# A separate unit order for each engine in the attention phase of a two-layer transformer kernel

## The chip, the cores and the metric

The kernel runs on one core of a Trainium2 chip. The core has a matrix engine (TensorE, PE in the profile), a vector engine (VectorE, DVE), an activation engine (ScalarE, ACT), a general engine (GpSimd, POOL) and a sequencer that only issues transfers (SyncE, SP). Each engine runs its own instruction list in order, and the lists meet at semaphores. The metric is the device time of one execution in microseconds (us), lower being better.

## The reference

The input is `x` of 8 batches with 256 tokens and 256 features. Four blocks follow, each one a layer norm, the block, and a residual addition:

```
q = rope(h @ W_Q.T); k = rope(h @ W_K.T); v = h @ W_V.T     # 16 query heads, 8 key heads, 16 features each
w = softmax(q k / sqrt(256)); x = x + (w v) @ W_O.T          # block 1, attention
gate = top-2 of sigmoid(h @ gate_w.T) + router_bias          # block 2, routed experts
x = x + sum_e gate_e * W2_e(silu(W1_e h) * W3_e h) + shared(h)
x = x + h + linear attention(h)                              # block 3
x = x + h + ternary feed-forward(h)                          # block 4
```

The change touches the part that computes block 1, the shared expert and the routing of block 2. Blocks 3 and 4 and the routed experts themselves are left as they are.

## The kernel before, in words

There are three phases. Phase A does attention, shared expert and routing, batch by batch; phase M runs the routed experts over tiles of gathered rows; phase B does blocks 3 and 4. The change is in phase A.

Phase A is a pipeline written out by hand. The work of a batch is cut into streams, and a stream into units, one Python generator per stream and engine, in which each `yield` ends a unit. The streams are L (layer norm and its transpose), Q (the projection to q, k, v, rope, and six "stacks" of transposed q and k), F (the first 8 of 16 score blocks and their row maxima), A (the other 8, the transposed maxima, then the exponentials and the product with v), T (division and transpose of the context), W (output projection and the second layer norm) and S (shared expert and routing). In step n the loop of `phase_a` runs L of batch n+1, Q and F of batch n, A of batch n-1, T and W of batch n-2 and S of batch n-3, in the order of the letters of one string, `PATTERN_A`, that all engines share. Where an engine has nothing to do in a slot it has an empty unit. Steps go from -1 to 10, so that step 5, say, has Q of batch 5 and A of batch 4, and the last three steps only drain the pipeline.

The units that matter here, by engine and by the name used below (line numbers are those of the profile):

- TensorE. "Projection 0" and "projection 1" are the two halves of q, k, v (`project`, the matmuls are in L1275 to L1277). "Scores 8" to "scores 15" are the score blocks of A (`scores`, L1371); each writes one of three banks, taken in turn as `FIRST_BANKS` says, and waits until the maxima of the block that had this bank before are taken. "Scores 0" to "scores 7" of F all use one bank. Then come the transposed maxima (L1271, from `nmx`), and eight turns "q0" to "q7" of scores again (L1402), each of which waits for both exponentials of the turn before; q0 also waits on `nm_in`, the arrival of the maxima in a row of `qT`. "Values 0" to "values 3" (L1353) are the products with v. "Up 0" and "up 1" are the shared expert's first matmuls.
- ScalarE. "exp q0" to "exp q7" (L727) are the exponentials, two per turn. `front` copies the transposed h (`ahT_hi`, L656); `project` evicts the projection (`raw`, L666), splits one expert's weights (`we_hi`, L696, work for phase M that rides along), and copies stacks (L675). `attend` begins with the copy `nmT` and then issues the two transfers of the maxima (L716).
- VectorE. `maxima` (L944) takes the row maxima, `stats` (L889 to L893) the layer norm's sums, `tail` the reciprocals and the division (L965, L967), `gated` the shared expert's products (L1057, L1059), `inner_split` its low parts. The routing (`choose`, `one_hot`, `rank`, `place`) is called inside the units of `shared`.
- GpSimd. Rope (L493 to L498), the low parts of the stacks, `rstd` (L488, L490) for both norms, the low part of the expert weights (`we_lo`, L532), and the scatter of row numbers (L578).
- SyncE issues the loads and stores of `x`, `x_mid` and `h_rows` in a loop over the steps (L418 to L429). Its list too is in order: a wait holds whatever is behind it.

## Time and profile before

| what | value |
|---|---|
| median of 3 runs | 677.25 us (675.54 to 681.34) |
| the profiled execution's own time | 683.19 us |
| its span, first to last instruction | 681.4 us |
| TensorE busy | 531.3 us, 78% of the span |
| VectorE busy | 404.9 us, 59% |
| ScalarE busy | 292.4 us, 43% |
| GpSimd busy | 281.8 us, 41% |
| mean granted TensorE clock | 0.894 of full speed |

An engine's busy time counts its computing instructions, not the issuing of transfers, and a busy engine need not be the one that the end waits for. The chain of waits follows the end of the execution back to its start, at each step to whatever ended last; a share in it is a share of the span. Phase A takes about the first 370 us, of which the steps with all streams alive take some 37 us each.

### The profile page before, as it was taken

Reading aid. Unit: us, or ns where it says so; the run is one execution under the profiler, and the core shown is the slowest. Engines: PE = TensorE matmul, PEld = TensorE weight load, DVE = VectorE, ACT = ScalarE, POOL = GpSimd, SP = SyncE. Lnnn points to the kernel's source line nnn. Section 1 sums busy time; section 2 is a strip of 40 time slices with the busy share of each in tenths; the row PEclk is TensorE's granted clock in tenths of the full one; section 3 lists DMA queues with packets and bytes.
Section 4 is the critical chain, followed back from the end, with each engine's and each line's share of the span. In section 5 each row is a group of like instructions: output and inputs, shape, how many; then the busy total and the mean of one; then the engine's idle time right before and its main releaser. Section 6 shows DMA issues by size and latency. Waiting matters only on the chain.

```text
span 681.4 us, 10447 instructions
## 1 busy us (share of the span) xinstructions
PE 531.3 (78%) x3558; PEld 428.2 (63%) x3558; DVE 404.9 (59%) x981; ACT 292.4 (43%) x617; POOL 281.8 (41%) x417
## 2 busy tenths in 40 slices
PE   3365978889888888887775397999906899999976
PEld 2243545656556564756465387989804788888875
DVE  2353364767677585756344364796515788888643
ACT  2404436373636455462511035755502455455432
POOL 3706152462627264540304323343157776654300
PEclk9657778999999899998996687999957999999988
DMA  8600000010100001010100075444351111110000
GB/s 292 246 0 17 1 2 32 1 62 2 48 17 24 25 13 37 1 48 2 47 15 17 21 247 163 113 110 112 98 191 46 35 51 40 38 31 14 16 16 31
DMA packets 31347, 39.56 MB, mean 58 GB/s; under 512 B 9632, under 2 KB 27552, under 8 KB 30400
## 3 DMA queue, kind: packets, MB, share of 16 engines
q1 hardware_dynamic: 26016, 25.31, 11.0%
q0 software_dynamic: 4432, 9.33, 5.3%
q10 hardware_dynamic: 848, 4.26, 1.6%
q8 instruction: 30, 0.49, 0.4%
q14 instruction: 21, 0.17, 0.1%
HBM read 27.25 MB, written 11.51 MB: 57 GB/s over the span
## 4 chain that ended last, share of the span: by engine, by line
PE 57%; DVE 16%; ACT 11%; DMA 5%; POOL 4%; issue 4%; ACTq 1%; SPq 0%; DVEq 0%; POOLq 0%
PE bank_c L1371 5%; DVE nmx L944 4%; PE bank_s L1271 4%; ACT pT L727 4%; PE bank_p L1271 3%; PE bank_c L1353 3%; PE bank_s L1402 3%; PE bank_c L1275 3%; PE bank_c L1276 3%; PE bank_c L1277 3%; PE bank_g L1275 2%; PE bank_c L1652 2%; PE bank_g L1276 2%; PE bank_g L1277 2%; PE bank_c L1653 2%
## 5 line engine op out<-in xcount | busy, mean ns | idle before, releaser
L727 ACT ACTIVATE pT<-bank_s 128x512 f32<-128x512 f32 x128 | 69.5, 595 | 41.5 <-PE bank_s L1402 40.7
L944 DVE TENSOR_REDUCE nmx<-bank_c 128x2 f32<-128x512 f32 x80 | 55.1, 689 | 46.7 <-PE bank_c L1371 40.3
L493 POOL TENSOR_TENSOR rt<-raw,rope_sb 128x384 f32<-128x384 f32 x16 | 16.1, 1004 | 122.6 <-ACT raw L666 109.3
L594 POOL DMA_INDIRECT xt<-h_rows,tb_x x39 | 37.7, 967 | 65.9 <-DMA tb_x<-row_ids 39.1
L1371 PE MATMUL bank_c<-kT,qT 64*128 64x256 f32 x160 | 44.4, 361 | 25.4 <-DVE nmx L944 20.7
L1371 PEld LDWEIGHTS bank_c<-kT,qT 64*128 64x128 f32 x160 | 26.6, 208 | 51.3 <-DVE nmx L944 36.1
L1402 PE MATMUL bank_s<-qT,kT 64*128 64x512 f32 x128 | 38.3, 525 | 9.9 <-ACT pT L727 5.5
L885 DVE TENSOR_TENSOR mh_lo<-bank_s,mh_hi 128x512 fp32r<-128x512 f32 (+1 forms) x42 | 27.3, 651 | 28.8 <-ACT mh_hi L656 20.3
L603 POOL DMA_INDIRECT yg<-y_rows,row x32 | 31.9, 998 | 23.3 <-DMA y_rows<-yt 14.7
L1353 PE MATMUL bank_c<-pT,vv 128*32 128x256 f32 x512 | 38.2, 420 | 1.3 <-ACT pT L727 1.2
L578 POOL DMA_INDIRECT row_ids<-tok,pos x32 | 32.0, 1000 | 9.2 <-issue 8.6
L944 DVE TENSOR_REDUCE nmx<-bank_s 128x2 f32<-128x512 f32 x48 | 30.8, 683 | 4.9 <-PE bank_s L1371 4.9
L1652 PE MATMUL bank_c<-w3q,fT_hi 128*128 128x256 f32 x96 | 26.3, 309 | 7.9 <-DVE fT_lo L885 7.9
L1275 PE MATMUL bank_c<-we_hi,mh_hi 128*128 x78 | 30.7, 394 | 1.6 <-DVE mh_lo L885 1.1
L532 POOL TENSOR_TENSOR we_lo<-we_raw,we_hi 128x1216 fp32r<-128x1216 f32 x8 | 22.2, 2778 | 22.7 <-ACT we_hi L696 22.7
L656 ACT ACTIVATE mh_hi<-bank_s 128x512 fp32r<-128x512 f32 (+1 forms) x42 | 23.8, 567 | 17.0 <-PE bank_s L1271 12.0
L1402 PEld LDWEIGHTS bank_s<-qT,kT 64*128 64x128 f32 x128 | 15.7, 198 | 20.9 <-ACT pT L727 12.5
L1276 PE MATMUL bank_c<-we_lo,mh_hi 128*128 x78 | 26.7, 342 | 0.0
L1277 PE MATMUL bank_c<-we_hi,mh_lo 128*128 x78 | 26.6, 341 | 0.0
L1275 PE MATMUL bank_g<-wa_hi,bhT_hi 128*128 128x360 f32 (+1 forms) x64 | 24.2, 378 | 2.8 <-DVE shd L1059 2.8
L1652 PEld LDWEIGHTS bank_c<-w3q,fT_hi 128*128 128x128 f32 x96 | 20.3, 211 | 9.5 <-ACT qb L843 5.4
L1653 PE MATMUL bank_c<-w3q,fT_lo 128*128 128x256 f32 x96 | 25.7, 302 | 0.0
(303 smaller groups left out, 1769.0 us busy)
## 6 DMA issues: line engine op xcount, KB each, us to landing
y_rows<-yt SPq DMA_DIRECT2D x39, 128.0 KB
we_raw<-in_w_e SPq DMA_DIRECT2D x4, 1216.0 KB, 13.5
xL<-in_x SPq DMA_DIRECT2D x8, 256.0 KB, 2.8
xW<-in_x SPq DMA_DIRECT2D x8, 256.0 KB
h_rows<-hB SPq DMA_DIRECT2D x8, 256.0 KB
x_mid<-xW SPq DMA_DIRECT2D x8, 256.0 KB, 2.1
xB<-x_mid SPq DMA_DIRECT2D x8, 256.0 KB
out_y<-xB SPq DMA_DIRECT2D x8, 256.0 KB, 2.1
```

What stands on the lines that cost most here:

```text
L594: ops.indirect_dma_start(xt[i % 4][:, :], None, h_d[:, :], bass.IndirectOffsetOnAxis(ap=tb_x[:, i:i + 1], axis=0)).then_inc(m_in[i % 4], 16)
L727: ops.activation(probs(a, h, tc), bS[h], ACT.Exp).then_inc(a_exp, 1)
L944: ops.tensor_reduce(dst, first_bank(u).rearrange("p (st n) -> p st n", st=NT), AX.X, ALU.max, negate=True).then_inc(a_max, 1)
L1271: return nc.tensor.transpose(dst, src, ident[:, :])
L1275: nc.tensor.matmul(ps, hi(k), w_hi(k), start=first and k == 0, stop=False)
L1276: nc.tensor.matmul(ps, hi(k), w_lo(k), start=False, stop=False)
L1277: ins = nc.tensor.matmul(ps, lo(k), w_hi(k), start=False, stop=k == kn - 1)
L1353: ins = nc.tensor.matmul(bank_c[32 * j:32 * j + 32, (a % 2) * S:(a % 2 + 1) * S], v_cols(b, tc, 2 * a + h), probs(a, h, tc)[:, g * S:(g + ...
L1371: ins = nc.tensor.matmul(first_bank(u)[:, st * S:(st + 1) * S], qT[r, q0:q0 + P], kT[r, a * S:(a + 1) * S], start=True, stop=True)
L1402: nc.tensor.matmul(bS[h], kT[r, a * S + tc * P:a * S + (tc + 1) * P], qT[r, 2 * a * S:(2 * a + 2) * S], start=True, stop=True).then_inc(a_ ...
L1652: nc.tensor.matmul(y, fT_hi[n // 2][:, a:a + P], w, start=n == 0, stop=False)
L1653: ins = nc.tensor.matmul(y, fT_lo[n // 2][:, a:a + P], w, start=False, stop=n == FCH - 1)
```

## The change

One string per engine takes the place of the shared string: `A_PE`, `A_ACT`, `A_DVE` and `A_POOL` for steps -1 to 7, and four `END_` strings that write out the three draining steps as one list. The empty units go. On TensorE the pairs of scores 8 to 15 become single units, on VectorE the pairs of maxima likewise, the output stream's addition and its sums become two units, and the routing becomes a stream R of its own. The two transfers of the maxima are issued by SyncE, at the head of its step loop, behind a wait on the copy `nmT`; ScalarE gets a wait on `r_eq_r`, of the batch before, ahead of the exponential for the router.

Written out unit by unit, the strings put the instructions in the same order as before, but for these places:

- TensorE, steps with Q and A: projection 1 comes ahead of scores 12 and 13, where it came behind them.
- ScalarE, steps with Q and A: the copy `ahT_hi` comes ahead of exp q1, where it came behind it; the split `we_hi` comes behind exp q2, where it came ahead of it; the transfers are gone.
- VectorE, steps with L and T: the first reciprocal and division of T come ahead of the sums of L, where they came behind them. The routing keeps its place among the other instructions, also in the draining steps.
- GpSimd: no difference.

```diff
@@ -62,7 +62,15 @@
 E_PIECES, E_LOADS = EXPERTS, 4
 
 
-PATTERN_A = "ASQAAQAQLTSAATSQSLTSASALQWAAQQAFAWSFWFAFAQFQFAFF"
+A_PE = "AASQAAQAAAATSATSSTSASALWAAQQAFAFWFAFAQFQFAFF"
+A_ACT = "SQQQLSASQSTALAAQAQQAAWAAQA"
+A_DVE = "AASAAAAAATLSTSRSRLTRSRLWWQFWFWFFQFQFFF"
+A_POOL = "QQQLQSSQWS"
+
+END_PE = "AASAAAAAATSATSSTSASAWAAAAWAAAststsstsswwrrrrrr"
+END_ACT = "SSASSTAAAAAAWAAAsssstwrrrr"
+END_DVE = "AASAAAAAATSTSRSRTRSRWWWWststspsptpspwwwwqqrqqrrrr"
+END_POOL = "SSWSsswsrrr"
...
-        LAGS = {"L": -1, "Q": 0, "F": 0, "A": 1, "T": 2, "W": 2, "S": 3}
-        A_SLOTS = {"L": 3, "Q": 9, "F": 8, "A": 15, "T": 3, "W": 3, "S": 7}
+        LAGS = {"L": -1, "Q": 0, "F": 0, "A": 1, "T": 2, "W": 2, "S": 3, "R": 3}
...
-        def phase_a(*streams):
-            assert {c: PATTERN_A.count(c) for c in A_SLOTS} == A_SLOTS
-            stream = dict(zip(A_SLOTS, streams))
-            for step in range(-1, BATCHES + 3):
-                live = {c: stream[c](step - lag) for c, lag in LAGS.items() if 0 <= step - lag < BATCHES}
-                for c in PATTERN_A:
+        def phase_a(order, end, **streams):
+            for step in range(-1, BATCHES):
+                live = {c: streams[c](step - lag) for c, lag in LAGS.items() if c in streams and 0 <= step - lag < BATCHES}
+                for c in order:
                     if c in live:
                         next(live[c])
+                assert all(next(rest, False) is False for rest in live.values())
+            late = {"A": ("A", LAST), "T": ("T", LAST - 1), "W": ("W", LAST - 1), "S": ("S", LAST - 2),
+                    "t": ("T", LAST), "w": ("W", LAST), "s": ("S", LAST - 1), "r": ("S", LAST),
+                    "R": ("R", LAST - 2), "p": ("R", LAST - 1), "q": ("R", LAST)}
+            live = {c: streams[n](b) for c, (n, b) in late.items() if n in streams}
+            for c in end:
+                next(live[c])
+            assert all(next(rest, False) is False for rest in live.values())
...
@@ -412,6 +425,11 @@
                 sp.dma_start(we_raw[:, c], w_e[:, c]).then_inc(e_in[i], 16)
 
             for step in range(-1, BATCHES + 3):
+                b = step - 1
+                if 0 <= b < BATCHES:
+                    sp.wait_ge(a_nmT, b + 1)
+                    for h in range(2):
+                        sp.dma_start(max_row(h).bitcast(F32), nmT[64 * h:64 * h + 4, :].bitcast(F32)).then_inc(nm_in, 16)
...
@@ -515,8 +533,6 @@
             def front(b):
                 rstd("attn", b)
                 yield
-                yield
-                yield
...
             def shared(b):
-                if b < LAST:
-                    for _ in range(3):
-                        yield
                 pool.wait_ge(r_eq_r, b + 1)
                 n = NT * EXPERTS
                 ops.tensor_tensor(v2(r_m, NT), eq_of(b)[:, 0], eq_of(b)[:, 1], ALU.add).then_inc(r_m_r, 1)
                 c = slice(b * TOPK * n, (b + 1) * TOPK * n)
                 ops.tensor_tensor(w_sel[:, c].rearrange("p (k t e) -> p k t e", k=TOPK, t=NT), eq_of(b), over_k(r_sc), ALU.mult)
-                if b < LAST:
-                    yield
-                    yield
+                yield
                 pool.wait_ge(r_rk, b + 1)
                 ops.tensor_tensor(kte(r_pk), eq_of(b), over_k(r_pf), ALU.mult).then_inc(r_pk_r, 1)
                 yield
...
@@ -680,7 +672,6 @@
                     act.wait_ge(c_in["shared"], 16)
                     ops.activation(wa_hi[:, O_UP:W_A], wa_raw[:, O_UP:W_A], ACT.Copy).then_inc(wa_hi_r, 1)
                 yield
-                yield
                 take(bP[0], aT_hi[:, :], a_ps, b + 1, a_hi)
...
             def attend(b):
-                for _ in range(4):
-                    yield
                 take(bS[0], nmT[:, :], a_nm, b + 1, a_nmT)
-                act.wait_ge(a_nmT, b + 1)
-                for h in range(2):
-                    act.dma_start(max_row(h).bitcast(F32), nmT[64 * h:64 * h + 4, :].bitcast(F32)).then_inc(nm_in, 16)
-                yield
                 yield
                 for q in range(8):
...
@@ -755,17 +731,16 @@
                     if t >= 1:
                         act.wait_ge(o_hid, at(b, NT, t))
                     if b < LAST:
+                        if b >= 1:
+                            act.wait_ge(r_eq_r, b)
                         ops.activation(r_e[:, t * EXPERTS:(t + 1) * EXPERTS], bG[0][:, SHID:GW], ACT.Exp, scale=-1.0)
                     ops.activation(sth[:, :], bG[0][:, 0:SHID], ACT.Tanh, scale=0.5).then_inc(o_th, 1)
                     yield
...
-                yield
-                yield
-                yield
-
-            phase_a(front, project, first, attend, tail, output, shared)
+
+            phase_a(A_ACT, END_ACT, L=front, Q=project, A=attend, T=tail, W=output, S=shared)
...
             def attend(b):
                 for u in range(8, 16):
                     maxima(b, u)
-                    if u % 2:
-                        yield
-                for _ in range(11):
                     yield
...
@@ -976,6 +945,7 @@
                 dve.wait_ge(o_wo, b + 1)
                 ops.tensor_tensor(x[:, :], bG[0], x[:, :], ALU.add).then_inc(o_xm, 1)
                 dve.wait_ge(o_xm, b + 1)
+                yield
                 stats("ffn", x)
                 yield
...
@@ -1068,43 +1038,32 @@
                 ops.tensor_tensor(x[:, :], bG[0], x[:, :], ALU.add).then_inc(o_xs, 1)
 
             def shared(b):
+                for t in range(NT):
+                    gated(b, t)
+                    yield
+                for t in range(NT):
+                    inner_split(b, t)
+                    yield
+                add_shared(b)
+                yield
+
+            def route(b):
                 if b == LAST:
                     dve.wait_ge(r_e_r, 1)
-                    choose(b)
-                    one_hot(b)
-                    gated(b, 0)
-                    yield
-                    rank(b)
-                    place(b)
+                else:
+                    dve.wait_ge(o_th, at(b, NT, NT))
+                choose(b)
+                yield
+                one_hot(b)
+                yield
+                rank(b)
+                yield
+                place(b)
+                if b == LAST:
                     tile_table()
-                    gated(b, 1)
-                    yield
-                    inner_split(b, 0)
-                    yield
-                    inner_split(b, 1)
-                    yield
-                    yield
-                    add_shared(b)
-                    yield
-                    yield
-                    return
-                for t in range(NT):
-                    gated(b, t)
-                    yield
-                inner_split(b, 0)
-                choose(b)
-                yield
-                inner_split(b, 1)
-                one_hot(b)
-                yield
-                yield
-                rank(b)
-                add_shared(b)
-                place(b)
-                yield
-                yield
-
-            phase_a(front, project, first, attend, tail, output, shared)
+                yield
+
+            phase_a(A_DVE, END_DVE, L=front, Q=project, F=first, A=attend, T=tail, W=output, S=shared, R=route)
...
                 pe.wait_ge(a_h, at(b, NT, NT))
                 if b >= 1:
                     pe.wait_ge(a_raw, at(b, NT, 0))
@@ -1317,9 +1274,6 @@
                 if b >= 1:
                     pe.wait_ge(a_ev_dve, 3 * b)
                 two(bP[0], aT_hi, aT_lo, 1, O_QKV, 512, 0, 512).then_inc(a_qkv, 1)
-                yield
-                yield
-                yield
                 yield
                 pe.wait_ge(a_stlo, at(b, NT, 1))
...
                 for u in range(8, 16):
                     scores(b, u)
-                    if u % 2:
-                        yield
+                    yield
                 pe.wait_ge(a_max, at(b, 16, 16))
                 for i in range(4):
                     ins = tr(bS[0][:, i * P:(i + 1) * P], nmx[:, i * P:(i + 1) * P])
                 ins.then_inc(a_nm, 1)
-                yield
                 yield
                 pe.wait_ge(nm_in, 32 * (b + 1))
...
+
+            phase_a(A_PE, END_PE, L=front, Q=project, F=first, A=attend, T=tail, W=output, S=shared)
```

## Rows read from the trace of the kernel before

**Rows 1.** Chain of waits, shares of the span by engine (the profile's page)

```profile
PE 57%; DVE 16%; ACT 11%; DMA 5%; POOL 4%; issue 4%; ACTq 1%; SPq 0%; DVEq 0%; POOLq 0%
```

**Rows 2.** Timeline of TensorE, step 5: start, duration, operation, count, [idle before, releaser]

```profile
202.56 0.50 PE L1371 MATMUL bank_c<-kT,qT 64*128 64x256 f32 x2 [0.54 <-DVE nmx L944]
202.99 0.50 PE L1275 MATMUL bank_p<-wa_hi,ahT_hi 128*128 128x512 f32 x1
...
204.58 0.51 PE L1371 MATMUL bank_s<-kT,qT 64*128 64x256 f32 x4
205.02 0.66 PE L1271 MATMUL bank_c<-ident,uo 128*128 128x128 f32 x4
```

**Rows 3.** Timeline of TensorE, step 5: stack 2, behind the copy of stack 0

```profile
221.63 0.66 PE L1271 MATMUL bank_p<-ident,ks 128*128 128x128 f32 x4 [0.70 <-ACT qT L675]
```

**Rows 4.** Timeline of ScalarE, step 5, around the transfers

```profile
208.74 1.22 ACTq L716 DMA_DIRECT2D qT<-nmT  x2
210.00 0.49 ACT L656 ACTIVATE sT_hi<-bank_g 128x384 fp32r<-128x384 f32 x1 [1.29 <-PE bank_g L1271]
```

**Rows 5.** Timeline of TensorE, step 5: first three transposes of the shared expert

```profile
209.37 0.55 PE L1271 MATMUL bank_g<-ident,shd 128*128 128x128 f32 x3 [0.71 <-DVE shd L1059]
```

**Rows 6.** Timeline of TensorE, step 1

```profile
61.77 0.79 PE L1402 MATMUL bank_s<-qT,kT 64*128 64x512 f32 x2 [3.79 <-DMA qT<-nmT]
...
64.53 1.11 PE L1271 MATMUL bank_p<-ident,hA 128*128 128x128 f32 x4
```

**Rows 7.** Who waited for the transfers of L716, whole execution: us, times

```profile
L716 ACTq DMA_DIRECT2D qT<-nmT x16: 580/581/1183, 58.6 to 321.0; - x16
...
  PE bank_s L1402: 3.8, 1
```

**Rows 8.** Timeline of ScalarE, step 1, transfers

```profile
58.64 1.80 ACTq L716 DMA_DIRECT2D qT<-nmT  x2
```

**Rows 9.** Timeline of SyncE, step 4: one transfer issued

```profile
179.04 0.37 SPq L418 DMA_DIRECT2D x_mid<-xW  x1
```

**Rows 10.** Timeline of VectorE, step 5

```profile
203.62 0.68 DVE L944 TENSOR_REDUCE nmx<-bank_c 128x2 f32<-128x512 f32 x1
...
206.32 0.42 DVE L889 BATCH_NORM_STATS2 attn_st<-xL 128x6 f32<-128x256 f32 x1
...
207.27 0.23 DVE L965 RECIPROCAL rec<-bank_c 128x16 f32<-128x16 f32 x1
...
208.24 0.52 DVE L1057 SCALAR_TENSOR_TENSOR shd<-sth,bank_g 128x352 f32<-128x352 f32 x1 [0.29 <-ACT sth L759]
```

**Rows 11.** Timeline of TensorE, step 2: transpose of the context, ahead of q0

```profile
99.15 1.12 PE L1271 MATMUL bank_c<-ident,cx 128*128 128x128 f32 x4 [0.81 <-DVE cx L967]
```

**Rows 12.** Timeline of ScalarE, step 5, from `we_hi` to exp q3

```profile
216.41 1.24 ACT L696 ACTIVATE we_hi<-we_raw 128x1216 fp32r<-128x1216 f32 x1
218.27 1.09 ACT L727 ACTIVATE pT<-bank_s 128x512 f32<-128x512 f32 x2 [0.62 <-PE bank_s L1402]
220.00 1.09 ACT L727 ACTIVATE pT<-bank_s 128x512 f32<-128x512 f32 x2 [0.65 <-PE bank_s L1402]
```

**Rows 13.** Timeline of ScalarE, step 1, from exp q1 to exp q2

```profile
64.63 1.08 ACT L727 ACTIVATE pT<-bank_s 128x512 f32<-128x512 f32 x2 [0.88 <-PE bank_s L1402]
65.67 0.60 ACT L656 ACTIVATE ahT_hi<-bank_p 128x512 fp32r<-128x512 f32 x1
66.17 1.21 ACT L696 ACTIVATE we_hi<-we_raw 128x1216 fp32r<-128x1216 f32 x1
67.28 1.08 ACT L727 ACTIVATE pT<-bank_s 128x512 f32<-128x512 f32 x2
```

**Rows 14.** Timeline of GpSimd, step 5

```profile
217.73 2.79 POOL L532 TENSOR_TENSOR we_lo<-we_raw,we_hi 128x1216 fp32r<-128x1216 f32 x1 [2.10 <-ACT we_hi L696]
...
220.74 0.70 POOL L490 TENSOR_TENSOR ffn_rs<-ffn_ve,mhalf 128x2 f32<-128x2 f32 x1
```

**Rows 15.** Timeline of VectorE, step 5: first use of that factor

```profile
225.04 0.73 DVE L899 TENSOR_SCALAR hB<-xW,ffn_mv,ffn_rs 128x256 f32<-128x256 f32 x2
```

More of the change, by code:

```diff
@@ L924, in project @@
             def project(b):
-                for _ in range(5):
-                    yield
                 if b >= 1:
@@ L1495, in shared @@
                 yield
-                yield
-            phase_a(front, project, first, attend, tail, output, shared)
+            phase_a(A_PE, END_PE, L=front, Q=project, F=first, A=attend, T=tail, W=output, S=shared)
             pe.wait_ge(m_tab, 1)
```

32 lines of the change are left out of this document (4 added, 28 removed).

## The prediction

> **What bounds the kernel now.** I read the chain of waits first. TensorE holds over half of it, and ScalarE's issuing of transfers has a share of its own, 1% of 681.4 us, some 7 us [rows 1]. That share is what a reader would expect this change to win, so the question is whether the end really hangs on it. A chain names one predecessor at each step; how close the second one comes has to be read from the timeline of a single step. I took step 5, with every stream alive, and followed TensorE, VectorE, ScalarE and GpSimd through it.
>
> No engine bounds such a step throughout. Its first part is TensorE's: projections, scores 10 to 15 and the "up" matmuls, with one stall of 0.54 us ahead of scores 13 [rows 2]. Then comes a relay through the shared expert: tanh on ScalarE, product on VectorE, transposes on TensorE, copy on ScalarE. In its last part exp q2, exp q3 and the copy of stack 0 follow one another on ScalarE, and TensorE idles 0.70 us for that copy ahead of stack 2 [rows 3]. All that the step does later lies behind this stack in TensorE's list. So time added before exp q3 is added to the step, and time saved counts only where no second input is as late.
>
> **The change part by part.** Most of it renames. Drawing both sets of strings out, I find routing at its old place on VectorE and GpSimd's list untouched; a unit is only a place where the generator stops, and costs no instruction. These parts cost 0. The new wait on `r_eq_r` is for the batch before, a whole step back, so also 0. Four moves are left.
>
> *Transfers to SyncE.* ScalarE gets back 1.22 us in each of 8 batches [rows 4]. What is late next? The copy behind them starts at 210.00, and its input, three transposes, is there at 209.37 + 0.55 = 209.92 [rows 5]; the issuing ends at 208.74 + 1.22 = 209.96. So 0.04 us is freed in each batch. The Trainium skill (DMA: Bandwidth & Descriptors, "Issuing engines are not separate DMA queues") says that issuing from another engine saves only the time that the sequencer needs to initiate the transfer. By that rule, taken as a gain, the sum would have 8 x 1.22 = 9.8 us here. I take the timeline's 0.04 us. On SyncE the two transfers stand in front of the stores and loads of their step, which become ready later in it; with SyncE's list waiting on the maxima, nothing due earlier is held, so 0.
>
> Step 1 is different: there TensorE waits 3.79 us for these very transfers [rows 6], the only such wait [rows 7]. Issuing took 1.80 us [rows 8], ending at 60.44, and q0 started 1.33 us later. On SyncE one issue takes 0.37 us for another form [rows 9]. With two of those q0 starts at 58.64 + 0.74 + 1.33 = 60.71, a gain of 1.06 us; at ScalarE's usual 0.58 us each [rows 7] it is 0.64; if the first issue is slow on SyncE also, 0. I take 1.06, whose row is SyncE's own.
>
> *Projection 1 ahead of scores 12.* The stall of 0.54 us goes. Next late: scores 15 need the bank of scores 12, hence the maxima of block 12. Projection 1 takes 204.58 - 202.99 = 1.59 us [rows 2]. The stall begins at 202.56 - 0.54 = 202.02; scores 12, now behind, give 2 x 0.11 us (four matmuls take 205.02 - 204.58), so it starts at 201.8 and ends near 203.4. Then scores 12 land at 203.9 (0.50 us a pair [rows 2]), their maxima at 204.6 (0.68 us [rows 10]), and scores 15 start then. Two matmuls after a stall hold TensorE for 0.43 us (202.56 to 202.99), so the next instruction starts at about 205.0; it now starts at 205.02. The stall has moved from block 13 to block 15. I take 0; the bounds are 0 and -0.54 us in each of steps 3 to 7. In step 2 the same reasoning gives 0.
>
> *First division ahead of the sums on VectorE.* The sums take 207.27 - 206.32 = 0.95 us [rows 10]. With the shared expert alive (steps 3 to 7) both are done before the product at 208.24, which waits 0.29 us for the tanh; the order does not matter: 0. In step 2 there is no shared expert, q0 stands behind the transposed context, and TensorE idles for its division [rows 11]. There up to 0.95 us comes off; I take 0.9.
>
> *`we_hi` behind exp q2, `ahT_hi` ahead of exp q1.* Today `we_hi` fills a gap that TensorE's wait for VectorE leaves before exp q2 (0.62 us idle still remain) [rows 12]. Behind exp q2 the gap is 0.65 us. In a row without waits the copy takes 67.28 - 66.17 = 1.11 us [rows 13], and neighbours overlap by some 0.1, so exp q3 starts 1.11 - 0.65 - 0.1 = 0.36, say 0.37 us later. That goes to the copy of stack 0 and so to stack 2 [rows 3]. The bounds are 0, and 1.24 - 0.65 = 0.59. It holds in steps 2 to 7, six times. `we_lo` on GpSimd waits for it, and starts at about 220.5 and not at 217.73, 2.8 us later, and the layer norm factor behind it with it: ready at 221.44 + 2.8 = 224.2 [rows 14], used at 225.04 [rows 15]; covered by 0.8 us.
>
> The earlier `ahT_hi` is free once the output projection lies between q1 and q2, from step 2 on. In step 1 nothing lies there. Exp q1 would wait for the transposed h, 64.53 + 1.11 = 65.64 [rows 6], plus the copy's 0.5 [rows 13], and start at 66.17 and not at 64.63: 1.54 us. Exp q2 makes up for part of it, having waited for `we_hi`, but q2 and q3 on TensorE, each waiting for the exponentials ahead, move by the whole amount: +1.5, bounds 0 and 1.54.
>
> **The sum.** Step 1: +1.5 - 1.06 = +0.5. Step 2: -0.9 + 0.37 = -0.5. Steps 3 to 7: 5 x (0.37 - 0.04) = +1.65. Step 8: -0.04. Together +1.6 us. Against the profiled execution's 683.19 us (span 681.4 and 1.8 around it) that is 684.8; this execution lies 5.9 us over the median of the runs, and the sum put on the median is 677.25 + 1.6 = 678.9 us, no change that can be told.
>
> **Rivals.**
> A. The issuing really is on the path. For it: the chain names it. Then each of 8 batches gives back 1.22 us, and the rest of the sum stays: 677.25 - 9.8 + 1.6 = 669 us. Against it: the 0.04 us above. The skill's rule by itself points here. Chance 0.12.
> B. Slower: `we_hi` takes the place of a wait in the exponential chain. Were the gap ahead of exp q3 gone when the copy comes there (it decides from a gap under 0.1 us), each of six steps would pay 1.11 us, and step 1 its 1.5 without SyncE's gain: 677.25 + 6.7 + 1.5 = 685.4 us. For it: 0.70 us of idle TensorE right behind. Against: 0.65 us of gap, whose two ends, q2 and q3, move together. Chance 0.08.
> C. The stall on TensorE goes and none comes back: 5 x -0.54 and -0.9, `we_hi` costing what I say: 677.25 - 2.7 - 0.9 + 0.5 + 2.2 = 676.4; with `we_hi` hidden also, 674. For it: four maxima in a row are 2.8 us of VectorE that may start sooner. Chance 0.22.
> D. The change does nothing, since the lists are nearly the same: 677.3 us. Chance 0.13.
>
> **How the numbers follow.** The forecast, 678.9, has 0.45. All bounds at their good end give -5 x 0.58 - 0.95 - 1.06 = -4.9, thus 672.3; all at the bad end 6 x 0.59 + 1.54 = +5.1, thus 682.3. The runs of one kernel lie between 675.54 and 681.34, so I widen both by about 1.5: 671 to 684. A measurement of this kernel tells about 1% from no change, 6.8 us. The forecast, C and D are all within that; a tail on either side goes to the outer cases: faster 0.13, same 0.79, slower 0.08.
>
> **What would show it.** In the changed profile `we_hi` stands between exp q2 and exp q3 with no idle time behind it, and TensorE's idle time ahead of stack 2 grows from 0.70 to about 1.1 us. The stall ahead of scores 13 is gone and one ahead of scores 15 is there. The copy behind the maxima starts no earlier against the transposes than now, although ScalarE has been idle for a microsecond. In step 1 q0 waits about 2.7 us, and exp q1 stands behind `ahT_hi`. I am wrong if the shared expert's copy starts well ahead of where the transposes put it now, if exp q3 keeps its 1.73 us distance from exp q2, or if the steps from exp q2 to exp q2 get shorter by half a microsecond or more.

## The result, and the profile after

The changed kernel takes 682.68 us (median of 20, 678.24 to 685.97), the kernel before 678.09 us beside it (median of 20, 674.93 to 684.13). The ratio is 1.0058, 95% interval 1.0037 to 1.0078: 3.9 us slower, inside the 1% that the prediction called no change. Forecast were 678.9 us and +1.6 us. Taken again on another chip with 12 executions the ratio is 1.0058 again (1.0027 to 1.0089). A ratio leaves out the few executions in a slower state of the chip, so it need not be the quotient of the two medians. A difference of a few us has to be read with care here: single executions of one kernel differ by 6 to 12 us, and most of that goes with the mean granted clock that each shows (the changed kernel took 680.30 us at 0.904 and 689.75 us at 0.885).

The profiled execution of the changed kernel took 683.15 us, 0.5 us over its median, that of before 683.19 us, 5.1 us over its median. So the two traces are equally long although the kernels are not; a difference in time can only be found step by step, and the last row of this table is the first surprise. It gives the distance from one copy of the row maxima to the next (the start of `nmT` on ScalarE), in us, from the timelines:

```
from step   1 to 2  2 to 3  3 to 4  4 to 5  5 to 6  6 to 7  7 to 8
before       38.35   37.48   36.91   37.35   38.10   36.84   36.68
after        34.40   37.27   42.50   36.64   37.04   37.04   36.97
```

From step 5 on, where nothing unusual happens, the period is 37.0 us and was 36.7 to 36.8 (the 38.10 of before has a stretch at half clock in it). That is the predicted loss. Steps 1 and 3 hold changes ten times larger that I did not foresee, and in this pair of traces they nearly cancel. The 4 us of step 1 need not belong to the order: before's trace has TensorE at a mean granted clock of 0.55 from 75 to 90 us, the changed one at 1.00, and the last section shows that the fourteen traces split by the execution that was profiled at least as well as by the order.

The steady loss first. ScalarE in step 6 of the changed kernel (start, duration, operation, count, idle before), to be held against [rows 12]:

```profile
253.66 1.08 ACT L707 ACTIVATE pT<-bank_s 128x512 f32<-128x512 f32 x2
255.94 1.09 ACT L707 ACTIVATE pT<-bank_s 128x512 f32<-128x512 f32 x2 [1.19 <-PE bank_s L1354]
256.91 1.22 ACT L687 ACTIVATE we_hi<-we_raw 128x1216 fp32r<-128x1216 f32 x1
258.02 1.09 ACT L707 ACTIVATE pT<-bank_s 128x512 f32<-128x512 f32 x2
258.97 0.62 ACT L667 ACTIVATE qT<-bank_p 128x512 fp32r<-128x512 f32 x1
```

`we_hi` fills the gap behind exp q2 and overfills it: exp q3 follows exp q2 by 258.02 - 255.94 = 2.08 us, with no idle time before it; it followed by 220.00 - 218.27 = 1.73 us before. Ahead of exp q2 ScalarE now idles 1.19 us where `we_hi` used to stand. TensorE in the same step, two instructions far apart, answering to [rows 2] and [rows 3]:

```profile
242.26 0.50 PE L1325 MATMUL bank_s<-kT,qT 64*128 64x256 f32 x2 [0.55 <-DVE nmx L916]
...
259.64 0.66 PE L1230 MATMUL bank_p<-ident,ks 128*128 128x128 f32 x4 [1.05 <-ACT qT L667]
```

Stack 2 waits 1.05 us for the copy of stack 0 (0.70 before). The stall ahead of scores 13 is gone, and one of the same length, 0.55 us, stands ahead of scores 15 (the first of the two lines).

Now the transfers. The copy of the shared expert, timeline of ScalarE, which stood behind them in [rows 4]:

```profile
245.79 0.60 ACT L648 ACTIVATE nmT<-bank_s 128x512 fp32r<-128x512 f32 x1
247.63 0.49 ACT L648 ACTIVATE sT_hi<-bank_g 128x384 fp32r<-128x384 f32 x1 [1.24 <-PE bank_g L1230]
```

ScalarE is idle for 1.24 us in place of issuing for 1.22 us, and the copy waits for TensorE's transposes as it did. Who waited for the transfers, over the whole execution (engine, operation, count; ns; then us and times), answering to [rows 7]:

```profile
L432 SPq DMA_DIRECT2D qT<-nmT x16: 572/582/770, 58.6 to 321.0; - x16
...
  PE bank_s L1354: 4.4, 2
```

One issue takes 582 ns on SyncE where it took 581 ns on ScalarE; the 0.37 us of [rows 9], for another form, was not the price. In step 1 (timelines of SyncE, TensorE and ScalarE), answering to [rows 6], [rows 8] and [rows 13]:

```profile
58.56 1.41 SPq L432 DMA_DIRECT2D qT<-nmT  x2
```

```profile
61.30 0.79 PE L1354 MATMUL bank_s<-qT,kT 64*128 64x512 f32 x2 [3.40 <-DMA qT<-nmT]
```

```profile
57.94 0.60 ACT L648 ACTIVATE nmT<-bank_s 128x512 fp32r<-128x512 f32 x1 [1.05 <-PE bank_s L1230]
...
65.20 0.60 ACT L648 ACTIVATE ahT_hi<-bank_p 128x512 fp32r<-128x512 f32 x1 [1.93 <-PE bank_p L1230]
65.70 1.08 ACT L707 ACTIVATE pT<-bank_s 128x512 f32<-128x512 f32 x2
67.66 1.09 ACT L707 ACTIVATE pT<-bank_s 128x512 f32<-128x512 f32 x2 [0.88 <-PE bank_s L1354]
68.63 1.22 ACT L687 ACTIVATE we_hi<-we_raw 128x1216 fp32r<-128x1216 f32 x1
70.31 1.09 ACT L707 ACTIVATE pT<-bank_s 128x512 f32<-128x512 f32 x2 [0.46 <-PE bank_s L1354]
```

q0's wait fell from 3.79 to 3.40 us, a gain of 0.39 us and not of 1.06. Exp q1 stands behind `ahT_hi`, as predicted. The second of the two waits for the transfers is new. It stands in step 2, where VectorE's earlier division was to let q0 start 0.9 us sooner. Timeline of TensorE in step 2, before and then in the changed kernel:

```profile
100.20 0.80 PE L1402 MATMUL bank_s<-qT,kT 64*128 64x512 f32 x2
```

```profile
95.45 0.50 PE L1354 MATMUL bank_s<-qT,kT 64*128 64x512 f32 x2 [0.99 <-DMA qT<-nmT]
```

The copy of the maxima starts at 96.37 and at 92.34 us, so q0 follows it by 3.83 us before and by 3.11 us now: 0.72 us are gained, and what q0 waits for is no longer the transposed context but the transfers.

What was not predicted is the end of step 3. VectorE, ScalarE and TensorE of the changed kernel there, a fence for each:

```profile
161.09 0.68 DVE L916 TENSOR_REDUCE nmx<-bank_s 128x2 f32<-128x512 f32 x1
165.08 0.69 DVE L916 TENSOR_REDUCE nmx<-bank_s 128x2 f32<-128x512 f32 x1 [3.31 <-remote]
```

```profile
160.22 0.48 ACT L658 ACTIVATE raw<-bank_p 128x384 f32<-128x384 f32 x1
165.03 0.28 ACT L656 ACTIVATE vv<-bank_p 128x128 f32<-128x128 f32 x1 [4.33 <-remote]
```

```profile
161.64 0.40 PE L1236 MATMUL bank_p<-wa_hi,ahT_lo 128*128 128x512 f32 x1
...
162.31 0.40 PE L1325 MATMUL bank_s<-kT,qT 64*128 64x256 f32 x2
165.82 0.79 PE L1325 MATMUL bank_s<-kT,qT 64*128 64x256 f32 x2 [3.11 <-DVE nmx L916]
```

TensorE's last product of the projection is recorded at 161.64, yet ScalarE, which only needs that product, starts `vv` at 165.03, and VectorE starts its maximum at 165.08. Both are released within 0.05 us, and the releaser is "remote", no instruction of an engine. These three engines stood still for over 3 us and then went on together; TensorE itself waited for VectorE's maximum. A late load of code would be an obvious reason, but no load was under way: the instruction queue's last 16 KB load before the pause begins at 149.5 us and takes 3.4 us, and from 155 to 168 us no transfer of any queue starts. Behind the pause the granted clock is at half. Changed kernel, stretches (us; busy us of PE, PEld, DVE, ACT and POOL with the number of instructions; granted clock, DMA share, GB/s):

```profile
161.00:165.00 4.00, 1.71 (x11) 1.04 (x9) 0.77 (x2) 0.00 (x0) 3.02 (x5) 1.00 0.00 0
165.00:172.00 7.00, 6.18 (x23) 5.88 (x24) 4.24 (x12) 2.01 (x6) 5.22 (x9) 0.52 0.00 0
172.00:176.00 4.00, 3.24 (x26) 2.62 (x24) 3.29 (x9) 2.78 (x6) 1.07 (x2) 0.98 0.03 8
```

### The profile page after: what moved, and what is told of

The parts are those of the page before. It is cut to its first block and busy times, and to the rows that moved or that the text cites. A ratio compares the mean times of both kernels' runs of the same rounds, so it can differ in the third digit from the quotient of the medians.

```text
span 681.3 us, 10454 instructions
## 1 busy us (share of the span) xinstructions
PE 526.5 (77%) x3558; PEld 427.3 (63%) x3558; DVE 405.1 (59%) x981; ACT 292.1 (43%) x617; POOL 281.4 (41%) x417
## 5 line engine op out<-in xcount | busy, mean ns | idle before, releaser
L586 POOL DMA_INDIRECT xt<-h_rows,tb_x x39 | 37.8, 969 | 67.2 <-DMA tb_x<-row_ids 47.6
L1325 PE MATMUL bank_c<-kT,qT 64*128 64x256 f32 x160 | 42.9, 350 | 21.0 <-DVE nmx L916 16.8
L1354 PE MATMUL bank_s<-qT,kT 64*128 64x512 f32 x128 | 36.9, 512 | 12.1 <-ACT pT L707 7.7
L1307 PE MATMUL bank_c<-pT,vv 128*32 128x256 f32 x512 | 36.7, 407 | 1.3 <-ACT pT L707 1.2
```

What stands on the lines that cost most here:

```text
L586: ops.indirect_dma_start(xt[i % 4][:, :], None, h_d[:, :], bass.IndirectOffsetOnAxis(ap=tb_x[:, i:i + 1], axis=0)).then_inc(m_in[i % 4], 16)
L1307: ins = nc.tensor.matmul(bank_c[32 * j:32 * j + 32, (a % 2) * S:(a % 2 + 1) * S], v_cols(b, tc, 2 * a + h), probs(a, h, tc)[:, g * S:(g + ...
L1325: ins = nc.tensor.matmul(first_bank(u)[:, st * S:(st + 1) * S], qT[r, q0:q0 + P], kT[r, a * S:(a + 1) * S], start=True, stop=True)
L1354: nc.tensor.matmul(bS[h], kT[r, a * S + tc * P:a * S + (tc + 1) * P], qT[r, 2 * a * S:(2 * a + 2) * S], start=True, stop=True).then_inc(a_ ...
```

## The experiments

Four parts of the change can be put back separately: ScalarE's order, TensorE's order, VectorE's order, and the engine that issues the transfers. Each expectation below names its own rivals. Ratios are to the kernel before, with runs of it interleaved; "interval" is always 95%. Each kernel has one trace, and its execution is seldom the median one: those of e4, e12, e11 and e10 took 5.7, 5.4, 3.9 and 1.8 us more than the medians of their kernels, those of e5, e6 and e7 4.0, 3.5 and 2.1 us less, the others are within 1.2 us. So only the length of single steps is read from traces.

**e1**: the change itself, beside the other three.

> The changed kernel again, as the yardstick for the three beside it. Ratio to the kernel before near 1.006, as in its 20 runs. In its profile the distance from exp q2 to exp q3 is 2.08 us in the steps with the projection (1.73 before), exp q1 of step 1 stands behind the transposed h, and q0 of step 1 waits about 3.4 us.

Measured: 684.79 us, ratio 1.0058 (1.0027 to 1.0089); steps 5 to 8 at 37.03, 37.01 and 37.02 us, step 3 to 4 42.43. The pause at the end of step 3 repeats (3.25 us on VectorE up to 166.12), and again the instruction load before it, from 150.6 for 3.3 us, had long ended.

**e2**: ScalarE's order put back.

```diff
-A_ACT = "SQQQLSASQSTALAAQAQQAAWAAQA"
+A_ACT = "SQQQLSASQSTAALQAAQQAAWAAQA"
```

> The changed kernel with ScalarE's order as before: exp q1, ahT_hi, we_hi, exp q2. Theory O (ScalarE's order is the loss): six times 0.35 us and some 1.5 us of step 1 come back, 3.6 us, 0.5% against the changed kernel, so a ratio to the kernel before of 1.000 or a little less (the earlier q0 of step 1 and the earlier division of step 2 are left as gains). Theory C (the loss is in code loading or clock, not in the order): no difference to the changed kernel, 1.006. Theory S (the transfers on SyncE are the loss): also 1.006.

Measured: 681.26 us, 0.9987 (0.9956 to 1.0018), periods 36.70, 36.71, 36.63.

**e3**: only `we_hi` back in its place, `ahT_hi` stays where the change put it.

```diff
-A_ACT = "SQQQLSASQSTALAAQAQQAAWAAQA"
+A_ACT = "SQQQLSASQSTALAQAAQQAAWAAQA"
```

> The changed kernel with we_hi back between exp q1 and exp q2, and ahT_hi left ahead of exp q1. Theory O splits in two: we_hi is 6 x 0.35 = 2.1 us of the loss, ahT_hi in step 1 the other 1.5 us. In step 1 we_hi then again delays exp q2, so part of the 1.5 us may be counted there. Ratio to the kernel before about 1.002. If the whole loss is we_hi's, 1.000; if it is step 1's, 1.004.

Measured: 681.21 us, 1.0003 (0.9972 to 1.0034), periods 36.63, 36.67, 36.62. Its ScalarE in step 6:

```profile
252.76 1.08 ACT L707 ACTIVATE pT<-bank_s 128x512 f32<-128x512 f32 x2
253.71 1.23 ACT L687 ACTIVATE we_hi<-we_raw 128x1216 fp32r<-128x1216 f32 x1
255.03 1.09 ACT L707 ACTIVATE pT<-bank_s 128x512 f32<-128x512 f32 x2
256.75 1.09 ACT L707 ACTIVATE pT<-bank_s 128x512 f32<-128x512 f32 x2 [0.64 <-PE bank_s L1354]
```

With `we_hi` ahead of exp q2 the distance of the two exps is 1.72 us and the gap of 0.64 us is back. The period falls by 0.38 us (e1 against e3, mean of three), what exp q3 was late (2.08 - 1.72 = 0.36 us): shown, and within 0.02 us the predicted amount. Of the three outcomes that I named by the ratio, 1.000, the one where all of the loss is `we_hi`'s, came nearest, but the interval holds 1.002 too.

**e4**: all four parts put back, written in the new strings.

```diff
-A_PE = "AASQAAQAAAATSATSSTSASALWAAQQAFAFWFAFAQFQFAFF"
-A_ACT = "SQQQLSASQSTALAAQAQQAAWAAQA"
-A_DVE = "AASAAAAAATLSTSRSRLTRSRLWWQFWFWFFQFQFFF"
+A_PE = "AASQAAAAQAATSATSSTSASALWAAQQAFAFWFAFAQFQFAFF"
+A_ACT = "SQQQLSASQSTAALQAAQQAAWAAQA"
+A_DVE = "AASAAAAAALTSTSRSRLTRSRLWWQFWFWFFQFQFFF"
...
+                act.wait_ge(a_nmT, b + 1)
+                for h in range(2):
+                    act.dma_start(max_row(h).bitcast(F32), nmT[64 * h:64 * h + 4, :].bitcast(F32)).then_inc(nm_in, 16)
```

(The five lines that issued them in SyncE's loop are taken out.)

> The changed kernel's text (streams, routing by itself, one string per engine) with strings that give every engine its order of before, and the transfers issued by ScalarE. Instruction for instruction this is the kernel before, but for the wait on r_eq_r. All theories of the order: 1.000. If writing routing as a stream of its own, or the added wait, costs something, it shows here as more than 1.002.

Measured: 679.31 us, 0.9973 (0.9945 to 1.0002). But for the added wait on `r_eq_r`, every engine's list of operations is here the same, in the same order, as in the kernel before, so this is also the measure of the measurement: two kernels with equal lists came out 0.27% apart, 1.8 us. A single pair of ratios that differ by 0.3% says little, and I lean on effects that more than one pair shows.

**e5**: ScalarE's and TensorE's orders back (`A_PE` as in e4).

> ScalarE's order is the old one here (as in e2), and TensorE's too: projection 1 stands behind scores 12 again. SyncE's transfers and VectorE's order stay those of the change. Theory M (moved stall): TensorE's order is worth nothing in steps 3 to 7, so the period from one copy of the row maxima to the next stays at 36.65 us (e2: 36.70, 36.71, 36.63), and the wait ahead of the scores moves back from block 15 to block 13. Theory W (the place of the projection does shorten the wait): the period gets longer by up to 0.54 us, 37.2. On the two unusual stretches, theory P (TensorE's order carries them): the distance of the row maxima of step 3 and step 4 falls from 42.5 to 37 us, and that of step 1 and step 2 rises from 34.4 to 38.4, which gives back nothing in the sum (4.0 against 5.5, about -1.5 us). If TensorE's order does not carry them they stay at 34.4 and 42.5. Ratio: 0.998 by M, 1.003 by W.

Measured: 678.18 us, 0.9983 (0.9956 to 1.0011). Periods 36.71, 36.72 and 36.59, as in e2, so by theory M the order of projection 1 is worth nothing in a steady step. From step 3 to 4 37.06 us, where e2 has 42.58. The same place in its trace, ScalarE and VectorE:

```profile
163.72 0.28 ACT L656 ACTIVATE vv<-bank_p 128x128 f32<-128x128 f32 x1 [3.94 <-PE bank_p L1236]
```

```profile
163.65 0.69 DVE L916 TENSOR_REDUCE nmx<-bank_c 128x2 f32<-128x512 f32 x1 [2.20 <-PE bank_s L1325]
```

The releaser is a matmul again, although the instruction load before it took much longer (from 148.6 for 11.4 us). But from step 1 to 2 it took 33.92 us, not the 38.4 of before: half of theory P fails, TensorE's order alone does not make the gain there.

**e6**: ScalarE's order back, and the transfers issued on ScalarE (the last three added lines of e4, and the ones for them on SyncE left out).

> ScalarE's order is the old one (as in e2), and ScalarE issues the two transfers of the row maxima again, right behind their copy. Theory N (not on the path): the two issues, 1.2 us together, end before VectorE's and TensorE's next results are there, so steps 3 to 7 stay within 0.1 us of e2's 36.65; step 1 loses 0.4 to 1.1 us, since there q0's exp waits for the transfers. Theory I (on the path): each step gets longer by up to 1.2 us, seven steps, 8 us, ratio about 1.010. On the two unusual stretches, theory T (SyncE's transfers carry them): the maxima of steps 3 and 4 come 37 us apart instead of 42.5, those of steps 1 and 2 38.4 instead of 34.4. Otherwise they stay. Ratio 0.999 to 1.001 by N.

Measured: 683.90 us, 1.0069 (1.0031 to 1.0108), periods 36.77, 36.76, 36.63 against e2's 36.70, 36.71, 36.63: at most 0.07 us each, near the 0.04 predicted. Step 1, timeline of ScalarE:

```profile
58.12 0.60 ACT L643 ACTIVATE nmT<-bank_s 128x512 fp32r<-128x512 f32 x1 [0.82 <-PE bank_s L1228]
58.75 1.80 ACTq L695 DMA_DIRECT2D qT<-nmT  x2
...
69.39 1.09 ACT L705 ACTIVATE pT<-bank_s 128x512 f32<-128x512 f32 x2 [0.94 <-PE bank_s L1352]
```

Exp q3 starts 69.39 - 58.12 = 11.27 us behind the copy of the maxima, in e2 10.88 us: SyncE's gain in step 1 is 0.39 us, twice measured now. The trace thus has 0.9 us in all for the transfers, and the ratios of e2 and e6 differ by 0.82%, 5.6 us: theory N holds in the steps and misses in the ratio. No stretch of the trace holds the rest; e11 was made for it. Theory T falls: steps 3 to 4 took 40.88 us and steps 1 to 2 34.25 us, neither 37 nor 38.4.

**e7**: ScalarE's and VectorE's orders back (`A_DVE` as in e4).

> ScalarE's order is the old one (as in e2), and VectorE divides the attention outputs of a batch after the sums of the next, as before the change. Theory Z (hidden): nothing in steps 3 to 7 (36.65 us each), at most 0.9 us lost in step 2, ratio 0.998 to 1.000. Theory V (the first division lets the output projection start earlier): up to 0.7 us lost in each of five steps, ratio 1.004. On the unusual stretches, theory D (VectorE's order carries them): steps 3 to 4 in 37 us instead of 42.5 and steps 1 to 2 in 38.4 instead of 34.4; otherwise as in e2.

Measured: 682.66 us, 1.0026 (0.9988 to 1.0064), periods 36.70, 36.76 and 36.61 us: nothing in the steady steps, theory Z there. The ratio is above Z's 0.998 to 1.000, though its interval holds both Z's and theory V's 1.004. In step 2 q0 starts 3.82 us behind the copy of the maxima again, against 3.12 us in e2, so the earlier division is worth 0.70 us there. The unusual stretches stay (32.40 and 41.83 us), so theory D falls.

**e8**: routing taken off the path. VectorE's order and the other lists are changed so that the experts are chosen and ranked after the attention output is out; TensorE's ranking is a stream of its own.

```diff
-A_PE = "AASQAAQAAAATSATSSTSASALWAAQQAFAFWFAFAQFQFAFF"
+A_PE = "AASQAAQAAAATSATSSTSASALWARAQQAFAFWFAFAQFQFAFF"
...
-A_DVE = "AASAAAAAATLSTSRSRLTRSRLWWQFWFWFFQFQFFF"
+A_DVE = "AASAAAAAATLSTSSLTSRRLWWRRQFWFWFFQFQFFF"
...
                 ins.then_inc(o_dn, 1)
+                yield
+
+            def route(b):
                 if b < LAST:
                     rank(b)
                 yield
...
```

(`A_ACT` is the one of e2, and the `END_` strings of TensorE, VectorE and GpSimd move the routing of the draining steps likewise.)

> Goes further than the change: the routing stream is taken out of the stretch between the row maxima and the sums. VectorE chooses the experts behind the sums and the transposed-add work, and ranks and places behind the statistics; TensorE's ranking matmuls are a stream of their own, behind q2's values. ScalarE's order is the old one (as in e2). Theory R (VectorE's routing lies on the path of the steps): about 1.1 us off each of steps 3 to 7 (period 35.5 instead of 36.65), and a little off the draining steps, in all 6 to 8 us off e2, ratio about 0.988. Theory H (the stretch is set by TensorE and ScalarE, and routing is hidden beside them): the period stays at 36.6, ratio 0.998. A third outcome, theory L: routing finishes later than GpSimd's scatter and the shared expert want it, so that the draining steps get longer by 2 to 4 us and the gain is eaten up.

Measured: 678.45 us, 0.9980 (0.9951 to 1.0010). From step 4 on 35.32, 35.57 and 35.58 us, then 37.00: theory R in the steady steps. VectorE of e2 and then of e8, from the first `sT_lo` to `oT_lo`:

```profile
284.23 0.56 DVE L860 TENSOR_TENSOR sT_lo<-bank_g,sT_hi 128x384 fp32r<-128x384 f32 x1 [0.54 <-ACT sT_hi L648]
284.70 0.16 DVE L996 TENSOR_SCALAR r_sc<-r_e 128x16 f32<-128x16 f32 x1
...
287.37 0.68 DVE L860 TENSOR_TENSOR oT_lo<-bank_c,oT_hi 128x512 fp32r<-128x512 f32 x1
```

```profile
279.31 0.56 DVE L860 TENSOR_TENSOR sT_lo<-bank_g,sT_hi 128x384 fp32r<-128x384 f32 x1 [0.54 <-ACT sT_hi L648]
280.51 0.56 DVE L860 TENSOR_TENSOR sT_lo<-bank_g,sT_hi 128x384 fp32r<-128x384 f32 x1 [0.64 <-ACT sT_hi L648]
281.00 0.69 DVE L860 TENSOR_TENSOR oT_lo<-bank_c,oT_hi 128x512 fp32r<-128x512 f32 x1
```

`oT_lo` comes 1.69 us behind the first `sT_lo` instead of 3.14 us, and the step is 1.1 us shorter. In the time there is less of it than in the trace: from the maxima of step 1 to those of step 8 e8 takes 255.07 us and e2 258.50, but the ratio moved by 0.07% alone, far from theory R's 0.988 and equal to theory H's 0.998. The mean granted clock went down with it: 0.892 over e8's executions, against 0.897 for before beside them and 0.898 in e2.

**e9**: the change, with TensorE's order alone back.

> The change as it is, with TensorE's order alone put back: projection 1 behind scores 12. Theory K (TensorE's order brings its code fetch at the end of step 3 into collision, as e2 against e5 suggests): the row maxima of steps 3 and 4 come 37 us apart instead of 42.5, the later periods stay at 37.0, and the ratio is 1.5 to 3 us under that of the change, 1.002 to 1.004. Theory A (what e2 and e5 differ by is the phase of one execution): the ratio stays at 1.006, and the stretch keeps its 42 us in this trace.

Measured: 681.29 us, 1.0011 (0.9978 to 1.0045), 0.47% under the change. Steps 3 to 4 and 4 to 5 take 39.26 and 39.00 us. They are shorter than 42.50 and 36.64 together by 0.9 us, not by 5: a pause of 3.90 us is in this trace too, here VectorE and then ScalarE:

```profile
163.83 0.69 DVE L916 TENSOR_REDUCE nmx<-bank_c 128x2 f32<-128x512 f32 x1 [3.90 <-remote]
163.91 0.28 ACT L656 ACTIVATE vv<-bank_p 128x128 f32<-128x128 f32 x1 [5.63 <-remote]
```

So TensorE's old order doesn't keep the pause away by itself; theory K holds in the ratio, and only in part in the trace. Its reason, a fetch of code in collision, is not borne out: the instruction load before the pause ran from 147.0 for 3.2 us, and the pause is from 159.9 to 163.8.

**e10**: the change with `ahT_hi` alone back, so that `we_hi` alone is late.

```diff
-A_ACT = "SQQQLSASQSTALAAQAQQAAWAAQA"
+A_ACT = "SQQQLSASQSTAALAQAQQAAWAAQA"
```

> The change with ahT_hi of step 1 back ahead of the exps' old place, so that of ScalarE's order only the weights' copy we_hi stays behind exp q2. With e1 and e2 it splits ScalarE's share (0.71 per cent, 4.8 us by the ratios, interval about 3 us either way). Theory W (we_hi costs 0.37 us in each of six steps): periods 37.0 as in the change, 2.2 us over e2, and step 1 as short as in e2; ratio 1.002. Theory H (ahT_hi in step 1 carries it): periods 36.65, ratio 0.999.

Measured: 685.33 us, 1.0075 (1.0044 to 1.0106), periods 37.00, 37.02, 37.04: theory W in the steps. Its ratio of 1.002 lies under the interval, and step 1 was not as short as in e2 (37.80 us to the next maxima against 32.39), with TensorE at a mean granted clock of 0.54 from 75 to 90 us. In step 1, timeline of ScalarE:

```profile
57.98 0.60 ACT L648 ACTIVATE nmT<-bank_s 128x512 fp32r<-128x512 f32 x1 [0.85 <-PE bank_s L1230]
...
68.81 1.09 ACT L707 ACTIVATE pT<-bank_s 128x512 f32<-128x512 f32 x2 [0.46 <-PE bank_s L1354]
```

10.83 us from the maxima to exp q3, and 70.31 - 57.94 = 12.37 us in the changed kernel: `ahT_hi` ahead of exp q1 costs 1.54 us in step 1.

**e11**: all orders back, transfers on SyncE.

> All three orders as before the change (as in e4), and only the transfers of the row maxima on SyncE. Theory N (they were hidden on ScalarE, but for step 1): 0.4 us under e4, ratio 0.997. Theory G (e6's 0.82 per cent over e2 is the price of the issues on ScalarE): the ratio falls by 0.5 to 0.8 per cent under e4, to 0.991. Theory P (that a move pays depends on where the other streams stand, so e6 doesn't carry over): ratio 0.996 to 1.000, with the distance of the maxima of steps 1 and 2 at 34 instead of 38.4.

Measured: 682.04 us, 1.0010 (0.9979 to 1.0042). Theory G falls: against e4 the move makes the kernel slower by 0.37% (the two intervals overlap), with periods of 36.70, 36.70, 36.65. Theory N's 0.997 is missed as well. Together with e6 that is -0.82% once and +0.37% once for the same edit, the transfers moved to SyncE. Steps 1 to 2 took 37.99 us, so theory P's 34 falls too, although its ratio holds. The kernels with TensorE's or VectorE's new order took 32.4 to 35.3 us there, but for e10 (37.80) and e12 below (37.97); before, e4 and e11, with neither, took 38.

**e12**: e8 with TensorE's old order.

```diff
-A_PE = "AASQAAQAAAATSATSSTSASALWARAQQAFAFWFAFAQFQFAFF"
+A_PE = "AASQAAAAQAATSATSSTSASALWARAQQAFAFWFAFAQFQFAFF"
```

> The best of the parts: routing off the path as in e8, ScalarE's order old, TensorE's projection 1 behind scores 12 as in e5, transfers on SyncE, VectorE's division first. Theory R (the parts add up): e8's periods of 35.5 us in steps 4 to 7 and e5's 37 us from step 3 to 4, span about 668, ratio 0.992 to 0.995. Theory C (what is gained in TensorE's idle time is given back in its clock, as e8's mean granted clock of 0.892 against e2's 0.898 hints): ratio 0.997 with periods of 35.5.

Measured: 675.99 us, 0.9909 (0.9876 to 0.9942), the fastest kernel of the study, faster than before and than the change by more than the intervals. Steps 5 to 7 take 35.57 and 35.55 us. Theory R's 0.992 to 0.995 lies mostly inside the interval, although the trace has a pause of 4.59 us on VectorE at the end of step 3 too (38.39 us from step 3 to 4, not 37). Theory C's 0.997 lies outside it.

## Why the prediction was right, and where it was not

Put as pairs that differ in one part, the ratios give, in per cent of the time (half of the interval in brackets):

```
part, as in the change            pairs                    mean           predicted
ScalarE's order                   e1-e2 +0.71 e9-e5 +0.28  +0.50 (0.31)   +3.7 us
TensorE's order                   e2-e5 +0.04 e1-e9 +0.47
                                  e8-e12 +0.71             +0.41 (0.25)    0
VectorE's order                   e2-e7 -0.39 e5-e11 -0.27 -0.33 (0.32)   -0.9 us
transfers on SyncE                e2-e6 -0.82 e11-e4 +0.37 -0.23 (0.33)   -1.3 us
```

One per cent is 6.8 us, so the means are +3.4, +2.8, -2.2 and -1.5 us, +2.5 in all, and the change measured +3.9. The scatter inside the last row is larger than its interval, and e4 missed 1 by 0.27%: to each mean belongs another us or two that the interval does not count.

Part of this scatter goes with the clock. Within the executions of one kernel 0.01 of mean granted clock goes with 3.7 us (slope over all 265 executions whose clock is recorded, correlation -0.81; least clear in e8). By this slope one can estimate what each pair would give at equal clock: ScalarE's order +3.9 and +2.7 us, TensorE's +0.7, +2.0 and +1.8, VectorE's -0.8 and -0.6, the transfers -2.7 and +0.9, each to within 1.5 us. The means are then +3.3, +1.5, -0.7 and -0.9 us, nearer to the forecast, and add up to +3.2; the change itself, e1 against before, stays at +4.0, as its clock was equal. This estimate leaves out whatever an order does to the clock, and no run here separates that from chance.

*`we_hi` behind exp q2* was right: +0.37 us a step forecast, 0.35 us by the exps' distance and 0.38 us by the period (e1 against e3), six times. The times give it more, 0.55% (e1-e3) and, across two chips, 0.88% (e10-e2), than the 2.2 us that six steps make. Much of the rest goes with the clock: e10's executions have a mean of 0.892, before's beside them 0.898, e2's 0.898; at equal clock the two pairs give 3.0 and 2.6 us. `we_lo` behind it stayed covered, as said. Rival B falls: a gap was there.

*`ahT_hi` ahead of exp q1*: forecast +1.5, shown 1.54 us in step 1. But the pairs e3-e2 (+0.16%) and e1-e10 (-0.17%) show no loss in the whole. That the next steps take it back is not shown: at equal clock the two pairs are +0.9 and +1.4 us, each to within 1.5.

*Transfers to SyncE.* Right that nothing hangs on them in a steady step (0.04 us said, at most 0.07 shown), and rival A falls with its 9.8 us: at 582 ns on SyncE against 581 ns on ScalarE, the sequencer's time was moved, and it was time in which ScalarE had nothing to do. The rule of the Trainium skill that I weighed it against (DMA: Bandwidth & Descriptors, "Issuing engines are not separate DMA queues") counts what the issuing engine gets back; the trace agrees that the engine gets it back, as 1.24 us of idle time. Rival A's own sum was off: 677.25 - 9.8 + 1.6 counts the transfers twice, and without my -1.3 for them it gives 670.4 us. The term of step 1 was mis-sized: I took 1.06 us from a row for another form on SyncE, and it was 0.39, between my bounds. The other row at hand, ScalarE's 580 ns for this very form, would have said 0.64. What is gained is just that the slow first pair took 1.41 us on SyncE and 1.80 us on ScalarE; later ones take as long on either.

*Projection 1 ahead of scores 12.* The mechanism was right in the steady steps, stall 13 gone and stall 15 there at 0.55 us, and e2 and e5 agree in the period within 0.04 us. Rival C falls. This is nevertheless the term of the prediction that was most off in size: I priced it at 0 from one clean step, and three pairs have it at +0.41%, +2.8 us (1.1 to 4.5), or +1.5 us (0.6 to 2.4) at equal clock. Either would be the largest part of the missing 2.3 us. Where it may come from is the end of step 3: from the maxima of step 3 to those of step 5, before, e4, e5 and e11 take 74.2 to 75.3 us, and the eight kernels with TensorE's new order 77.0 to 79.3. The two others with the old order (e9 78.3, e12 76.4) do not separate so well. The pause with the "remote" release is in all eight traces with the new order (2.87 to 5.00 us on VectorE) and in three of the six with the old one (2.92 in e11, 3.90 in e9, 4.59 in e12; none in before, e4 and e5). With one trace of each kernel, chance can't be told from order here: e5's execution, without a pause, was 4.0 us under its median. The pause does not come from a load of code in any way that the traces show: in nine of the eleven the instruction load before it had ended when it began, and before, e4 and e5 had loads of 9.6 to 11.4 us and no pause. Its cause stays open. What the orders do differ in is what TensorE has left to do in it, here VectorE's pause in the changed kernel and then in e9:

```profile
161.80:165.10 3.30, 0.91 (x8) 0.53 (x6) 0.02 (x1) 0.07 (x1) 2.23 (x5) 1.00 0.00 0
```

```profile
159.90:163.80 3.90, 3.90 (x25) 3.08 (x23) 0.04 (x1) 0.00 (x0) 1.69 (x4) 1.00 0.00 0
```

In all eight traces with the new order TensorE is busy for 0.9 to 1.0 us of the pause, since scores 15 wait for VectorE's maxima; with the old order it has the "up" matmuls still ahead and is busy for 3.90 of 3.90 us (e9), 2.90 of 2.90 (e11) and 3.91 of 4.60 (e12). So, by its records, TensorE is not what stopped, and it pays less of the same pause with the old order: it idles 1.91 us behind it in e9 and 3.11 us in the changed kernel. The price of the pause is for a good part the clock behind it: in e11, the one trace where the clock stays full behind the pause, steps 3 to 5 took 75.3 us, 1.0 more than before.

*First division ahead of the sums.* Forecast -0.9 in step 2, where q0 starts 0.7 us sooner: 3.11 to 3.15 us behind the copy of the maxima in the ten traces with the new order, 3.81 to 3.83 us in the four with the old one. The stall for the division goes, and the transfers of the maxima, which I had as a wait of step 1 alone, now end last. By the times it is -2.2 us (0 to -4.4), at equal clock -0.7; in steady steps 0, as shown by e7.

*The sum.* Predicted +1.6 for the changes that one reads in the steps, measured +3.9. The direction and the bound of 1% held, and so did the mechanism of `we_hi`, `ahT_hi`, the moved stall and the hidden transfers; in step 2 it was another input that came last. That the sum came so near has some luck in it: the stretches of 3 to 5 us in steps 1 and 3, which differ from trace to trace, were in no term.

## What to carry to other kernels

Take the period of a steady step from a trace before and after an edit, and you can tell 0.1 us; the timed medians of this kernel tell about 2 us, so a claim needs either six steps in a trace or several pairs. An operation moved into a gap costs its length less the gap (1.11 - 0.65 - 0.1 us here), so look for one longer than the operation: ahead of exp q2 it was. Issuing taken off an engine that would wait anyway gives nothing; work ahead of the one product that everybody waits for, as routing here, gives most of its length back in the trace (1.1 of 1.45 us a step in e8). And compare each traced execution with its kernel's median before you call a stretch of it the effect of an order.

## What the runs showed of the hardware that was not expected

The time of one kernel follows TensorE's granted clock. Stretches of e11, whose traced execution had a mean clock of 0.884, and then of e5, 0.905 (us; busy us of PE, PEld, DVE, ACT and POOL with the number of instructions; granted clock, DMA share, GB/s):

```profile
75.00:90.00 15.00, 12.94 (x71) 7.85 (x72) 6.86 (x11) 5.04 (x10) 0.00 (x0) 0.62 0.01 2
90.00:105.00 15.00, 10.80 (x45) 6.69 (x45) 9.02 (x21) 5.56 (x13) 9.56 (x16) 0.73 0.03 5
```

```profile
75.00:90.00 15.00, 12.39 (x83) 7.70 (x83) 9.41 (x15) 5.60 (x11) 1.43 (x2) 0.89 0.01 2
90.00:105.00 15.00, 10.99 (x72) 7.45 (x71) 8.35 (x23) 9.10 (x18) 11.09 (x17) 0.89 0.05 19
```

TensorE was busy for as long in both, and put 116 instructions through in the one at a granted clock of 0.62 and 0.73, and 155 in the other at 0.89: part of the stretch is at 1.2 and not at 2.4 GHz, and a busy share does not show it. This is the 4 us between steps 1 and 2: the five traces with 37.8 to 38.4 us there (before, e4, e10, e11, e12) have a mean granted clock of 0.54 to 0.62 from 75 to 90 us, the nine with 32.4 to 35.3 us 0.89 to 1.00. That an order decides it is not shown. TensorE's or VectorE's new order is in all of the nine, but also in e10 and e12. Another reading divides all fourteen: the five were executions 1.8 to 5.7 us over the median of their kernel, the nine at most 1.2 us over it. By that reading a kernel has the stretch in some executions and not in others. A second trace of one kernel would have settled it.

The other is the pause of 3 to 5 us at the end of step 3, which ends on VectorE and ScalarE at once and by no engine's instruction. In the attention phase it came at this place alone, and in 11 of 14 traces; in ten of the eleven the granted clock went to half behind it.
